# Hybrid attention, FFN and state-space kernel: projected rows added to x in DRAM by accumulating transfers, with a new order inside the attention slots

### Which function is being tuned?

```python
mixed = x @ w_qkv                      # x: layer-normalised
z, b_raw, a_raw = x @ w_z, x @ w_b, x @ w_a
mixed = silu(sum over 4 taps of shifted mixed * conv_w)
q, k, v = split(mixed)                 # q, k l2-normalised, repeated for 2 value heads
g = -(exp(A_log) * softplus(a_raw + dt_bias)); beta = sigmoid(b_raw)
def step(state, inp):
    state = state * exp(g_t)
    delta = (v_t - einsum(k_t, state)) * b_t
    state = state + einsum(k_t, delta)
    return state, einsum(q_t, state)
core = norm_w * (core * rms_inv) * silu(z_heads)
return core.reshape(B, T, VALUE_DIM) @ w_out
...
x = x + attention(layernorm(x))
x = x + ffn(layernorm(x))
x = x + state_space(layernorm(x))
x = x + ffn(layernorm(x))
```

### What was edited?

The projected rows no longer go to x in SBUF. ScalarE copies them from PSUM to one of three staging buffers (`copy_out`), and POOL starts a transfer from there that adds them to the rows in DRAM (`add_out`); x is first copied to that place, DRAM to DRAM. The rows of the first batch are loaded where they are normalised, and the reload of x for the second batch is gone. On TensorE the turning of o stands behind product `b` (behind `a` in a slot of two products). The products of a unit are dealt out with the three-product slots first: 3, 3, 2, 3, 3, 2, 3, 2 in place of 2, 3, 2, 3, 3, 2, 3, 3. The convolution input has four buffers in place of two. On VectorE the residual comes first in its slot and the gate of o behind the eviction of product `a`; on ScalarE norms and the eviction of v come after the scan's scaling.

```diff
+STAGES = 3
...
+def products_by(k):
+
+    return -(-UNIT_PRODUCTS * k // PER_UNIT)
...
-    first, last = (UNIT_PRODUCTS * (k + i) // PER_UNIT for i in range(2))
+    first, last = products_by(k), products_by(k + 1)
...
-        x = sb("x", [P, NC, D])
-
+        out_stage = sb("out_stage", [P, STAGES, D])
...
-        raw = sb("raw", [P, 2, PAD + T])
+        raw = sb("raw", [P, 4, PAD + T])
...
-            return raw[:, (tile + tile // 2) % 2, PAD + half * BANK:PAD + (half + 1) * BANK]
+            return raw[:, tile, PAD + half * BANK:PAD + (half + 1) * BANK]
...
-                before = {0: tile - 1, 1: tile - 3, 2: tile - 1, 3: tile - 3}[tile % 4]
-                if before >= 0:
-                    e.wait_ge(on["conv"], 3 * before + 3)
+                if unit > 0:
+                    e.wait_ge(on["conv"], 3 * (tile - 4) + 3)
+
+        def added(place, count):
+
+            return 16 * sum(at % STAGES == place for at in range(count))
...
-                e.dma_start(x[:, 2 * k:2 * k + 2, :], rows).then_inc(on[f"x_load{k}"], 16)
+                e.dma_start(row_space[0][k // 2][:, 2 * (k % 2):2 * (k % 2) + 2, :], rows).then_inc(on[f"x_load{k}"], 16)
...
-            def store_x(N, t):
-                e.wait_ge(on["x_add"], 8 * N + t + 1)
-                e.dma_start(x_out[N // HK][t * P:(t + 1) * P, :], x[:, t, :]).then_inc(on["x_store"], 16)
+            for b in range(B):
+                e.dma_start(x_out[b], x_in[b]).then_inc(on["x_copy"], 16)
+
+            def wait_added(count):
+                for place in range(STAGES):
+                    e.wait_ge(on[f"x_added{place}"], added(place, count))
...
-                N, t = unit_at(slot - 1, WOUT)
-                if N == HK - 1:
-                    store_x(N, t)
-                    e.wait_ge(on["x_store"], 16 * (t + 1))
-                    if t > 0:
-                        e.wait_ge(on["x_again"], 16 * t)
-                    e.dma_start(x[:, t, :], x_in[1][t * P:(t + 1) * P, :]).then_inc(on["x_again"], 16)
-                if N == UNITS - 1:
-                    store_x(N, t)
...
-            e.wait_ge(on["x_store"], 16 * NC * B)
+            wait_added(NC * UNITS)
...
-                n_out, t_out = unit_at(slot, WOUT)
-                if n_out is not None:
-                    N, t = n_out, t_out
-                    for ahead in turned_in(N, t):
...
                 if "a" in products:
                     product(products["a"])
...
                 if "b" in products:
                     product(products["b"])
+
+                n_out, t_out = unit_at(slot, WOUT)
+                if n_out is not None:
+                    N, t = n_out, t_out
+                    for ahead in turned_in(N, t):
+                        at = 8 * N + ahead
+                        if ahead % HALF == 0:
+                            e.wait_ge(on["o_scaled"], 2 * N + ahead // HALF + 1)
+                        if N < UNITS - 1:
+                            if at > 0:
+                                e.wait_ge(on["out_copy"], at)
+                        elif ahead >= 2:
+                            e.wait_ge(on["oT_copy"], at - 1)
+                        else:
+                            e.wait_ge(on["a_weight"], 4 * UNITS)
+                        for r in range(REP):
+                            made = e.transpose(turned_o(N, ahead)[:, r, :], o[:, at % O_RING, r, :], c["ident"][:, :])
+                        made.then_inc(on["oT_pe"], 1)
...
+            def copy_out(slot):
+                n, t = unit_at(slot, WOUT)
+                if n is not None:
+                    at = 8 * n + t
+                    e.wait_ge(on["wout_pe"], at + 1)
+                    if at >= STAGES:
+                        e.wait_ge(on[f"x_added{at % STAGES}"], added(at % STAGES, at))
+                    e.copy(out_stage[:, at % STAGES, :], out_rows(n, t)[:, :]).then_inc(on["out_copy"], 1)
...
             for slot in range(ATTENTION_SLOTS):
-                n = unit_at_only(slot - 1, 6)
-                if n is not None:
-                    norms(n)
-                for p in range(2):
-                    n = unit_at_only(slot - 1, 10 + p)
-                    if n is not None:
-                        evict_v(n, 2 * p + 1)
-
...
+                copy_out(slot - 1)
                 n_scan, t_scan = unit_at(slot, SCAN)
...
+                n = unit_at_only(slot - 1, 6)
+                if n is not None:
+                    norms(n)
+                for p in range(2):
+                    n = unit_at_only(slot - 1, 10 + p)
+                    if n is not None:
+                        evict_v(n, 2 * p + 1)
                 read_at(slot, "a")
...
-            def add_x(slot):
-                n, t = unit_at(slot, WOUT)
-                if n is not None:
-                    at = 8 * n + t
-                    e.wait_ge(on["wout_pe"], at + 1)
-                    if n == HK:
-                        e.wait_ge(on["x_again"], 16 * (t + 1))
-                    elif n > 0:
-                        e.wait_ge(on["x_add"], at - 7)
-                    e.tensor_tensor(x[:, t, :], out_rows(n, t)[:, :], x[:, t, :], ALU.add).then_inc(on["x_add"], 1)
...
-                add_x(slot - 1)
...
                     made.then_inc(on["resid"], 1)
-
-                gate_out(slot)
...
                 read_at(slot, "a")
+                gate_out(slot)
...
+            def add_out(slot):
+                n, t = unit_at(slot, WOUT)
+                if n is not None:
+                    at = 8 * n + t
+                    if at == 0:
+                        e.wait_ge(on["x_copy"], 16 * B)
+                    e.wait_ge(on["out_copy"], at + 1)
+                    e.dma_start(x_out[n // HK][t * P:(t + 1) * P, :], out_stage[:, at % STAGES, :],
+                                accum_op=ALU.add).then_inc(on[f"x_added{at % STAGES}"], 16)
...
+                add_out(slot - 1)
+            add_out(ATTENTION_SLOTS - 1)
```

More of the change, by code:

```diff
@@ L144 @@
 Z_STAGE = {3: 0, 4: 1, 5: 2, 6: 0}
+def products_by(k):
+    return -(-UNIT_PRODUCTS * k // PER_UNIT)
 def product_slot(g):
     unit, at = divmod(g, UNIT_PRODUCTS)
-    return PER_UNIT * unit + next(k for k in range(PER_UNIT) if at < UNIT_PRODUCTS * (k + 1) // PER_UNIT)
+    return PER_UNIT * unit + next(k for k in range(PER_UNIT) if at < products_by(k + 1))
 def products_of(slot):
@@ L192 @@
 ATTENTION_SIGNALS = """
-    x_load0 x_load1 x_load2 x_load3 x_next x_again
-    params conv_rows gc_store x_store w_pair0 w_pair1 w_out0 w_out1
-    decay00 decay01 decay10 decay11 part_store part_load0 part_load1
+    x_load0 x_load1 x_load2 x_load3 x_next x_copy x_added0 x_added1 x_added2
+    params conv_rows gc_store w_pair0 w_pair1 w_out0 w_out1
+    decay00 decay01 decay10 decay11 part_store
     z_store0 z_store1 z_store2 z_load0 z_load1
@@ L201 @@
     stats xn gate_in softplus g_in gc gates dve_read conv col_beta decay_sub lT a_weight base inv_dve resid state o_add
-    part_sum oT_copy x_add
+    part_sum oT_copy out_copy
     zeroed select k_weight mask square o_square o_factor o_scaled w_sum
@@ L447, in sync @@
                         if step >= 2:
-                            e.wait_ge(on[f"part_load{step % 2}"], 16 * (step // 2))
+                            e.wait_ge(on[f"x_load{2 + step % 2}"], 16 * (step // 2 + 1))
                         e.dma_start(halves[:, m - 1, :, :], dram["x_parts"][m - 1].rearrange("p (k t) -> p k t", k=2)).then_inc(
-                            on[f"part_load{step % 2}"], 16)
+                            on[f"x_load{2 + step % 2}"], 16)
                 for g in products_of(slot - 1).values():
@@ L497, in sync @@
                     e.wait_ge(on["product"], UNIT_PRODUCTS * UNITS)
-                    e.wait_ge(on["x_store"], 16 * NC)
+                    wait_added(NC * HK)
                     for q in range(NH):
@@ L661, in product @@
                 if pair == PAIRS * HK:
-                    e.wait_ge(on[f"part_load{step % 2}"], 16 * (step // 2 + 1))
+                    e.wait_ge(on[f"x_load{2 + step % 2}"], 16 * (step // 2 + 2))
                 weight = {3: w_pair[:, pair % 2, 0, 0:2, :], 4: w_pair[:, pair % 2, 1, 2:4, :]}.get(m)
@@ L815, in tensor @@
                     if N == UNITS - 1:
-                        e.wait_ge(on["x_add"], 8 * N + max(t - 1, 0))
+                        e.wait_ge(on["out_copy"], 8 * N + max(t - 1, 0))
                         if t == 1:
@@ L983, in scalar @@
                         col = first_tile(n % HK)[i]
-                        e.activation(conv[:, p % 3, :], raw[:, (i + i // 2) % 2, PAD:PAD + T], ACT.Copy,
+                        e.activation(conv[:, p % 3, :], raw[:, i, PAD:PAD + T], ACT.Copy,
                                      scale=conv_w[:, PAD, col:col + 1]).then_inc(on["tap3"], 1)
@@ L1000, in scalar @@
                         e.preload_act_table_set(EXP_SET)
-                read_at(slot, "b")
                 if slot in (5, 6):
```

(25 more changed lines are left out.)

### Where does the old version spend its time?

The page is one execution under the profiler, slowest core; times in us unless marked ns, Lnnn a source line. Parts: engine busy times, 40 slices in busy tenths (PEclk is TensorE's granted clock), DMA queues, the critical chain, the costliest instruction groups (busy, mean ns, idle before and its releaser), DMA issues. The chain is left out here.

```text
span 4796.8 us, 82457 instructions
## 1 busy us (share of the span) xinstructions
PE 4223.9 (88%) x29435; PEld 2356.7 (49%) x29435; DVE 3551.7 (74%) x8784; ACT 2371.7 (49%) x5639; POOL 778.9 (16%) x854
## 2 busy tenths in 40 slices
PE   7888888888888888888888888888889999999999
PEld 4455544554545554455454555444544444444444
DVE  5777777777777777777777777777755598999960
ACT  3454444444545444444444444444544565665543
POOL 2222222222222222222222222222100000000000
PEclk9999999999999999999999999999999999999999
DMA  2211111111111121211111111111111254545420
GB/s 87 76 45 45 52 60 45 46 53 45 54 49 45 56 71 62 78 45 54 45 50 53 45 45 52 55 51 45 63 47 37 85 164 149 165 157 177 159 92 13
DMA packets 257224, 337.93 MB, mean 70 GB/s; under 512 B 22030, under 2 KB 121618, under 8 KB 256818
## 3 DMA queue, kind: packets, MB, share of 16 engines
q1 hardware_dynamic: 256818, 332.67, 22.3%
HBM read 286.46 MB, written 46.14 MB: 69 GB/s over the span
## 5 line engine op out<-in xcount | busy, mean ns | idle before, releaser
L667 PE MATMUL bank<-x_blocks,rows_b 128*128 128x512 f32 x1920 | 1026.8, 669 | 10.1 <-ACT raw L902 5.1
L1370 DVE SCALAR_TENSOR_TENSOR conv<-raw,conv_w,conv 128x1024 f32<-128x1024 f32 x384 | 539.1, 1404 | 200.6 <-ACT conv L984 191.4
L667 PEld LDWEIGHTS bank<-x_blocks,rows_b 128*128 128x128 f32 x1920 | 380.2, 213 | 358.4 <-issue 337.7
L821 PE MATMUL bank<-w_out_unit,oT 128*128 128x512 f32 x1008 | 533.2, 655 | 2.3 <-DVE oT L1282 2.3
L727 PE MATMUL bank<-ident,o 128*128 128x128 f32 x512 | 120.9, 322 | 354.4 <-DVE x L1189 354.4
L667 PE MATMUL bank<-x_blocks,w_pair 128*128 128x512 f32 x768 | 386.7, 636 | 11.4 <-DVE common L1266 11.4
L1450 POOL TENSOR_TENSOR rows_b<-w_pair 128x256 f32<-128x256 f32 x288 | 228.8, 799 | 809.6 <-PE bank L667 809.6
L1640 PE MATMUL bank<-xnT_f,w_gu 128*128 128x512 f32 x704 | 325.0, 605 | 1.2 <-ACT xnT_f L2139 0.9
L1659 PE MATMUL bank<-w_down,hidden 128*128 128x512 f32 x704 | 316.8, 593 | 1.7 <-DVE x_blocks L1718 1.7
L1649 PE MATMUL bank<-xnT_f,w_gu 128*128 128x512 f32 x704 | 316.8, 593 | 0.5 <-DVE hidden L1680 0.5
L2209 ACT ACTIVATE step_decay<-dt,rate 128x512 f32<-128x512 f32 x256 | 183.4, 720 | 216.8 <-DVE h L2318 214.6
(11 more groups left out here) (266 smaller groups left out, 8397.6 us busy)
## 6 DMA issues: line engine op xcount, KB each, us to landing
rows_b<-bc_rows SPq DMA_DIRECT2D x256, 256.0 KB, 3.6
rows_c<-bc_rows SPq DMA_DIRECT2D x256, 256.0 KB, 3.7
w_pair<-in_w_qkv SPq DMA_DIRECT2D x128, 256.0 KB, 4.3
decay<-gc_rows SPq DMA_DIRECT2D x64, 512.0 KB, 4.7
z<-z_rows SPq DMA_DIRECT2D x64, 512.0 KB, 3.8
z_rows<-x_blocks SPq DMA_DIRECT2D x96, 256.0 KB, 5.8
w_pair<-in_w_z SPq DMA_DIRECT2D x64, 256.0 KB, 3.3
w_out_unit<-in_w_out SPq DMA_DIRECT2D x32, 512.0 KB, 5.1
```

What stands on the lines that cost most here:

```text
L667: made = e.matmul(bank[:, :], weight[:, j, :], part(0, m)[:, j, :], start=j == 0 and step < 3, stop=j == 1, skip_group_check=True)
L821: made = e.matmul(out_rows(N, t)[:, :], turned_to(N, t)[:, r, :], w_out[:, N % 2, r, :], start=r == 0, stop=r == REP - 1)
L1370: e.scalar_tensor_tensor(acc, raw[:, (i + i // 2) % 2, tap:tap + T], conv_w[:, tap, col:col + 1], acc, ALU.mult, ALU.add).then_inc(on["con ...
```

### What were the times without the change?

| what | value |
|---|---|
| median of three runs | 4790.44 us (4789.84 to 4790.61) |
| profiled execution, its own time | 4798.73 us |
| its span | 4796.8 us |
| mean granted TensorE clock | 0.943 of full speed |
| TensorE matmul busy | 4223.9 us (88%) |
| VectorE busy | 3551.7 us (74%) |
| ScalarE busy | 2371.7 us (49%) |
| POOL busy | 778.9 us (16%) |
| mean busy share of the DMA engines over the attention stage (1000 to 2000 us) | 0.18 |

### Faster or slower?

Change in run time: -10.3%.

| | before | after |
|---|---|---|
| median | 4790.14 us | 4295.93 us (4292.53 to 4299.02, four runs) |
| ratio | | 0.897, 95% interval 0.8954 to 0.8985 |
| span of the profiled execution | 4796.8 us | 4290.5 us |
| mean granted TensorE clock | 0.943 | 0.979 |
| matmul busy | 4223.9 us | 4038.1 us |

What follows compares the result with a forecast made beforehand. Attention was taken as bounded by TensorE's in-order stream standing still for VectorE. From 4790 us, minus 265 (wait), 20 (buffers) and 35 (clock), plus 30 (costs), gave 4500 us, range 4390 to 4635.

Steps and rivals of the forecast that it cites:

- The wait: TensorE before the turning of o, held by VectorE's addition to x: 75% of 354 us gained, 265 us.
- The buffers: Four convolution buffers and earlier products shorten VectorE's first-tap and ScalarE's free-buffer waits; little on the path, perhaps 20 us.
- The clock: TensorE's granted clock in attention, 0.93 against 0.98 in the last stage, may rise halfway with fewer pauses, some 35 us.
- The costs: Copy of x in DRAM ahead of the first weight loads and the last accumulating transfers, together perhaps 30 us lost.
- The feared case: POOL's accumulating transfers hold POOL or staging buffers beyond a 13.6 us slot, stalling TensorE: about 4900 us; slower 0.04.

### Why the time fell by 494 us, and why the forecast was too cautious

**The main cause.** TensorE's stream stood still in front of the turning of o, because VectorE released the bank only at the start of its next slot, behind a long tail of other instructions. One slot of the kernel before, in order of time (start, us):

```profile
2030.09 3.93 DVE L1370 SCALAR_TENSOR_TENSOR conv<-raw,conv_w,conv 128x1024 f32<-128x1024 f32 x3 [2.64 <-ACT conv L984]
2031.38 1.88 PE L821 MATMUL bank<-w_out_unit,oT 128*128 128x512 f32 x4
...
2038.85 0.29 DVE L1169 TENSOR_TENSOR n_base<-n_base,base_ident 128x128 f32<-128x128 f32 x1
2039.06 0.68 DVE L1189 TENSOR_TENSOR x<-bank,x 128x512 f32<-128x512 f32 x1
```

The projected rows were in the bank by 2033.3 us, and VectorE came to add them at 2039.06 us. The wait for that was 354.4 us over the kernel; in front of the same turning 5.2 us are left after the change. Each half of the change removes most of it alone: turning o behind the second product, with VectorE still adding, left 94 us of the wait and took 4470 us; moving the addition to ScalarE's copy and POOL's transfers, with o still turned first, left 85 us and took 4567 us. They overlap: with everything else in place, turning o ahead of the products again cost nothing that can be told (4301 against 4296 us). The slow clock behind these pauses and the convolution buffers, both below, make up the rest of the 494 us.

**The wait: right in kind, and nearly right in size.** The kernel took 4296 us; the forecast was 4500 us in a range of 4390 to 4635 us. The forecast counted 75% of the wait in front of the turning as gained, 265 us, and expected the remainder to come back as waits for the residual or for ScalarE's u. In the traces the wait fell by 349 us; 80 us came back in front of the residual (from 2.4 to 82.1 us) and 32 us in front of the state (from 12.1 to 44.2 us), which leaves about 237 us. TensorE's whole idle time in attention fell by more, from 513 to 192 us, chiefly because its wait for u fell from 88 to 6 us instead of staying.

**The buffers: the step that missed the path.** The forecast said that little of VectorE's wait for the first tap and of ScalarE's wait for a free convolution buffer lies on the path, perhaps 20 us. With two buffers and the old dealing put back the kernel took 4426 us, 130 us more than the whole change; with the four buffers kept and only the dealing put back it took 4298 us. So the buffers are worth about 130 us here, part of it by the clock. The path ran through another engine's order of instructions: with two buffers ScalarE stood 4 us before an eviction into a buffer still in use, the copy of u stood behind it in program order, and TensorE waited 102 us in all for u. The kernel before has the same: ScalarE stood 129.9 us, 32 times, before that eviction, and TensorE waited 88 us for u. The forecast read 49.7 us of that wait in 2,000 us and took it for a cost that would remain.

**The clock: the term that was mis-sized most.** The forecast allowed 35 us. TensorE's matmul time in attention fell by 179 us, though no matmul was removed. The trace of the kernel before shows how a pause is paid twice. TensorE in order of time (start, us; the end of a line names the idle time before it):

```profile
2034.94 0.59 PE L707 MATMUL bank<-state,kq 128*128 128x256 f32 x2
2035.37 0.27 PE L709 MATMUL bank<-ident,kq 128*128 128x128 f32 x1
2039.80 0.69 PE L727 MATMUL bank<-ident,o 128*128 128x128 f32 x2 [4.16 <-DVE x L1189]
2040.29 3.62 PE L667 MATMUL bank<-x_blocks,rows_b 128*128 128x512 f32 x4
...
2048.14 1.88 PE L667 MATMUL bank<-x_blocks,w_pair 128*128 128x512 f32 x4
```

and the same stretch by windows (PEclk is the third number from the end):

```profile
2036.00:2037.00 1.00, 0.00 (x0) 0.00 (x0) 0.84 (x7) 0.98 (x6) 0.00 (x0) 1.00 0.00 0
2037.00:2038.00 1.00, 0.00 (x0) 0.00 (x0) 0.89 (x5) 1.00 (x1) 0.00 (x0) 0.97 0.00 0
2038.00:2039.00 1.00, 0.00 (x0) 0.00 (x0) 0.90 (x4) 0.99 (x2) 0.00 (x0) 0.50 0.00 0
2040.00:2044.00 4.00, 4.00 (x7) 1.92 (x7) 3.70 (x8) 0.24 (x1) 2.56 (x3) 0.50 0.02 4
2045.00:2049.00 4.00, 4.00 (x77) 2.69 (x76) 0.66 (x1) 2.83 (x4) 2.23 (x3) 1.00 0.00 0
```

During the 4.16 us pause the granted clock falls from 1.00 to 0.50, that is from 2.4 to 1.2 GHz, and stays there until past 2044 us; the product behind the pause takes 3.62 us, the one at 2048 us 1.88 us. This agrees with the Trainium skill, "TensorE: Matmul & The Clock Gate", section "What's actually happening", by which the slow clock is the resting state and activity releases it. When part of these pauses of the kernel before was filled with matmuls that nobody reads, and nothing else changed, the granted clock rose from 0.943 to 0.979, the time fell by 137 us and TensorE's own busy time, without the filling, by 168 us. The forecast went wrong by taking the stage's mean clock, 0.93 against 0.98 in the dense stage, and granting it only half of the way, on matmul time that it then discounted again; the clock in attention came all the way, to 0.98.

**The costs.** The forecast set 30 us against the gain for the copy of x in DRAM and the last transfers. No such loss is seen: in its first 300 us the kernel after runs 1,766 matmuls, the kernel before 1,652, and the stages behind attention take 1,274 us after 3016 us, where they took 1,280 us after 3516 us. The feared case, POOL or the staging buffers held for longer than a slot, did not come about: a transfer takes 870 ns of POOL and lands after 4.6 us, and ScalarE waited 4.3 us in all for a staging buffer.

**The sum from rows.** In attention: 321 us less idle time and 179 us less busy time, 500 us; with 6 us less behind it this is the 506 us between the two profiled spans (the two profiled executions lie 12 us further apart than the medians). Against the forecast the clock came out 144 us larger, the waits that the buffers ended 62 us larger, the costs 36 us smaller and the main wait 28 us smaller, which is about the 204 us of the miss. By experiment, everything but the buffers and the new dealing gives 361 us (4426 us), and the buffers 130 us on top. Inside the 361 us the parts don't add: moving the turning alone gives 316 us and moving the transport alone 225 us, both on the kernel before. What the new order inside VectorE's and ScalarE's slots gives by itself was not isolated and stays open.

### What carries over to other kernels?

When an engine that bounds the kernel waits at one place of its in-order stream, release that place from an engine that gets there early, or move work in front of it; here either alone took away about three quarters of the wait. A long pause of TensorE has to be priced at its length plus the half-clock stretch behind it, read from the window after the pause and not from a stage's mean. When a small wait names an engine that only copies, look at what stood in front of that copy in its program: here it was a full buffer, two engines away.

### What did the runs show of the hardware that was not expected?

VectorE's subtraction of the decay (128 x 1024, two operands and the result in SBUF) had run in 1215 to 1226 ns in all 64 instances before. In the kernel after some take up to 3640 ns, and the mean between 800 and 2600 us is 2351 ns. VectorE and POOL in order of time in the kernel after:

```profile
1763.56 3.48 DVE L1349 TENSOR_TENSOR decay<-decay,col_beta 128x1024 f32<-128x1024 f32 x1
1763.71 1.56 POOL L1444 TENSOR_TENSOR rows_b<-w_pair 128x512 f32<-128x512 f32 x1
1764.95 1.00 POOL L1447 TENSOR_TENSOR rows_b<-w_pair 128x256 f32<-128x256 f32 x1
1765.64 1.45 POOL L1480 TENSOR_TENSOR o_rstd<-o_rstd,q_factor 128x8 f32<-128x8 f32 x1
```

The long instance lies over POOL's weight sums, which the new dealing puts into that slot; with only the old dealing put back all 64 take 1212 to 1227 ns again, while with the new dealing kept and o turned first they take up to 3620 ns. The Trainium skill, "SBUF — State Buffer", section "SBUF: two separate sides", says that VectorE and GpSimd hold one shared pair of ports in turn, each for a whole instruction, if VectorE's has two inputs in SBUF and GpSimd's reads SBUF; the overlap above fits this, though the port itself was not isolated. It cost no time that can be told: the kernel with the old dealing took 4298 us against 4296 us.
